# Causal attention with a routed feed-forward: probability blocks transposed from contiguous keys, rotation in the projections' PSUM banks, seven shared banks

### What is the reference?

```python
xn = layernorm(x)                                   # x: (1, 2048, 256)
q, gate, k, v = split(xn @ w_qkv.T)                 # 16 heads of q and gate, 4 of k and v, D = 128
q = rope(layernorm(q) * q_norm_w + q_norm_b)        # each head over its 128 columns
k = rope(layernorm(k) * k_norm_w + k_norm_b)
scores = q @ k.T / sqrt(128), causal                # each k, v head serves 4 q heads
out = (softmax(scores) @ v) * sigmoid(gate) @ w_o.T
ffn = sum over the top 2 of 8 experts of prob * (relu(xn @ w_fc[e]) ** 2 @ w_proj[e])
return x + out + ffn                                # all in float32
```

### What does the change do?

The fold reads 32 neighbouring keys for each square where it read every fourth key. A unit then comes out with other blocks on each partition, so the spill is written by four transfers of 32 partitions that put the blocks in place, and the fetch reads each partition's 4 KB in one piece. The rotation's products and sums, which were written to `t_same` in SBUF, are written in place over the projections in their PSUM banks `Q` and `KV`; these banks stay taken until the rotation is over. The variance is formed on GpSimd from the sum of squares, with the factor D moved into the norm's weights. The two banks for TensorE's transposes join the five shared ones. All orders of steps and of banks are new.

```diff
@@ -29,7 +29,7 @@
 LN_EPS = 1e-5
 QK_EPS = 1e-6
 MASKED = -3.0e38
-NBANK = 5
+NBANK = 7
 PT_RING = 3
 UNIT = 4
 UNITS = {t: t // UNIT for t in range(8, T)}
@@ -55,7 +55,7 @@
 ROUTE_PARTS = ((0, E), (E, E + E * E), (E + E * E, E + E * E + NSLOT), (E + E * E + NSLOT, 2 * E + E * E + NSLOT))
 ROUTE_CONSTS = ROUTE_PARTS[-1][1]
 
-FREED_BY = {"Q": "q_take", "KV": "v_lo", "G": "tanh", "QT": "q_lo", "KT": "k_lo", "OUT": "out_add",
+FREED_BY = {"Q": "rope_b", "KV": "rope_b", "turn_probs": "p_lo", "G": "tanh", "QT": "q_lo", "KT": "k_lo", "OUT": "out_add",
             "scores": "exp", "H": "hid_lo", "Y": "y_take", "XS": "xs_lo", "XT": "xT_lo", "L": "logit_copy",
             "LT": "route", "RANK": "pos"}
 
@@ -78,90 +78,93 @@
 }
 
 ORDERS = {
-    "pe": ("ABAEEAABBBBFCBBEGGEBEBJJJJKFKEGGFLJJJFJCKCEKCGGELCJJJLJKC...
...
-    "dve": ("BGCHGGBHDGBBBAKJCJCDDIDDCCJDGLLJKDDPPPJPJDQQLLMPPPJJEPJM...
...
+    "pe": ("ABAAAEBEBEFBFEGGBJJJCCJCKECKELGGFJJBBELECJJGGKFKEBBCLJJJC...
...
+    "dve": ("BCGHHGBGAGBDCIDDKJJCJBLLDBPPPDJJPKJMEEQCQLLJJKPPDDJPPCQQ...
...
 }
 
-BANKS = ("01234012340213421340240240340134010431243014301324031243012...
...
+BANKS = ("01234560246132610263016345260352650320143234200142012045601...
...
 
 
 
@@ -422,7 +425,7 @@
         for step in engine:
             total[step[0]] = total.get(step[0], 0) + 1
             number[step] = total[step[0]]
-    fill = {step: n + 1 for n, step in enumerate(bank_of)}
+    fill = {step: n + 1 for n, step in enumerate(step for step in bank_of if step[0] != "turn_probs")}
 
     with ExitStack() as ctx:
         def sb(name, shape, dt=F32):
@@ -509,6 +512,7 @@
         variance = sb("variance", [P, HG + 1])
         rstd = sb("rstd", [P, HG + 1])
         minus_half = sb("minus_half", [P, HG + 1])
+        least_variance = sb("least_variance", [P, HG + 1])
         neg_chunk_max = sb("neg_chunk_max", [P, 2, 2, 4])
         neg_max = sb("neg_max", [P, 2, 2])
         chunk_sum = sb("chunk_sum", [P, 2, HG, 4])
@@ -546,7 +550,6 @@
 
 
         banks = [ctx.enter_context(nc.psum_tensor(f"bank{b}", [P, CHUNK], F32)) for b in range(NBANK)]
-        pt_bank = [ctx.enter_context(nc.psum_tensor(f"pt_bank{b}", [P, CHUNK], F32)) for b in range(2)]
         o_bank = ctx.enter_context(nc.psum_tensor("o_bank", [P, CHUNK], F32))
 
         def bank(*step):
@@ -602,8 +605,9 @@
 
 
         freed_by = {
...
+            "turn_probs": lambda g, t, p, i: (pt_lo_done, number["p_lo", g, t, p, i]),
             "G": lambda g, t, q: (gate_done, g * T + t + q + 1),
             "QT": lambda g, t: (qk_lo_done, 2 * (g * T + t) + 1),
             "KT": lambda g, t: (qk_lo_done, 2 * (g * T + t) + 2),
@@ -816,16 +820,17 @@
 
                         old = units[n - KEPT_UNITS]
                         w.wait_ge(fetched[land_slot[old]], 16 * (land_use[old] + 1))
-                    sp.dma_start(kept_units[n % KEPT_UNITS], folded[:, fold_places[slot]].rearrange("p j b h c -> p (j b h c)"))\
-                        .then_inc(spilled[slot], 16)
+                    kept = kept_units[n % KEPT_UNITS].rearrange("(j r) (i n) -> i r j n", r=32, i=4)
+                    for i in range(4):
+                        sp.dma_start(kept[i], folded[32 * i:32 * i + 32, fold_places[slot]].rearrange("p j b h c -> p j (b h c)"))\
+                            .then_inc(spilled[slot], 16)
                 elif kind == "fetch":
                     n, slot, before = unit_number[a], land_slot[a], land_before[a]
-                    w.wait_ge(spilled[fold_slot[a]], 16 * (fold_use[a] + 1))
+                    w.wait_ge(spilled[fold_slot[a]], 64 * (fold_use[a] + 1))
                     if before is not None:
 
                         w.wait_ge(pvd_done, number["pvd", *before, 1])
-                    kept = kept_units[n % KEPT_UNITS].rearrange("p n -> (p n)").rearrange("(i k n) -> k i n", i=4, k=P)
-                    sp.dma_start(folded[:, land_places[slot]].rearrange("p i b h c -> p i (b h c)"), kept)\
+                    sp.dma_start(folded[:, land_places[slot]].rearrange("p i b h c -> p (i b h c)"), kept_units[n % KEPT_UNITS])\
                         .then_inc(fetched[slot], 16)
                 elif kind == "xs_load":
                     m = a[0]
@@ -879,6 +884,7 @@
                 if kind == "pool_consts":
                     pool.memset(minus_half[:], -0.5).then_inc(pool_consts, 1)
                     pool.memset(ones_b[:], 1.0).then_inc(pool_consts, 1)
+                    pool.memset(least_variance[:], D * QK_EPS)
                     pool.memset(sel_b[:, T * E:(T + 1) * E], 0.0).then_inc(pool_consts, 1)
                     pool.memset(mask[:, 0:CHUNK - P], 0.0).then_inc(pool_consts, 1)
                 elif kind == "x_rstd":
@@ -892,9 +898,10 @@
                         .then_inc(rstd_x_done, 1)
                 elif kind == "ln_tables":
                     w.wait_ge(tables_in, 16)
-                    pool.tensor_scalar(ln_w[:, 0, :], ln_w[:, 0, :], -(D ** -0.5), None, ALU.mult).then_inc(pool_consts, 1)
+                    pool.tensor_scalar(ln_w[:, 0, :], ln_w[:, 0, :], -1.0, None, ALU.mult).then_inc(pool_consts, 1)
+                    pool.tensor_scalar(ln_w[:, 1, :], ln_w[:, 1, :], D ** 0.5, None, ALU.mult).then_inc(pool_consts, 1)
                     pool.tensor_scalar(ln_b[:, 0, :], ln_b[:, 0, :], -(D ** -0.5), None, ALU.mult).then_inc(pool_consts, 1)
-                    w.wait_ge(pool_consts, 6)
+                    w.wait_ge(pool_consts, 7)
                     for full, swapped in ((ln_w, ln_ws), (ln_b, ln_bs)):
                         pool.tensor_scalar(swapped[:, :, 0:64], full[:, :, 64:128], -1.0, None, ALU.mult)
                         pool.tensor_scalar(swapped[:, :, 64:128], full[:, :, 0:64], 1.0, None, ALU.mult)\
@@ -904,7 +911,7 @@
                     n = g * T + t
                     cos_t = angles[:, t % 2, 0:1, :].to_broadcast([P, 4, D // 2])
                     sin_t = angles[:, t % 2, 1:2, :].to_broadcast([P, 4, D // 2])
-                    w.wait_ge(pool_consts, 8)
+                    w.wait_ge(pool_consts, 9)
                     w.wait_ge(angles_in[t % 2], 16 * (n // 2 + 1))
 
                     w.wait_ge(same_done, n)
@@ -933,6 +940,9 @@
                 elif kind == "rstd":
                     g, t = a
                     n = g * T + t
+                    w.wait_ge(sumsq_done, n + 1)
+                    w.wait_ge(pool_consts, 9)
+                    pool.tensor_tensor(variance[:], sumsq[:], least_variance[:], ALU.add).then_inc(variance_done, 1)
                     w.wait_ge(variance_done, n + 1)
 
                     w.wait_ge(rotated_done, n)
@@ -1102,7 +1112,7 @@
                     w.wait_ge(pt_filled, n)
 
                     w.wait_ge(pv_done, n - PT_RING)
-                    act.activation(pT_hi[:, n % PT_RING, 0:width], pt_bank[n % 2][:, 0:width], ACT.Copy)\
+                    act.activation(pT_hi[:, n % PT_RING, 0:width], bank("turn_probs", *a)[:, 0:width], ACT.Copy)\
                         .then_inc(pt_hi_done, 1)
                 elif kind == "d_hi":
                     half, slot = a[4], land_slot[a[:4]]
@@ -1306,24 +1316,19 @@
                     g, t = a
                     n = g * T + t
                     w.wait_ge(qkv_read, 3 * n + 2)
+                    w.wait_ge(variance_done, n)
                     dve.tensor_reduce(sumsq[:], squares[:], AX.X, ALU.add).then_inc(sumsq_done, 1)
-                    w.wait_ge(sumsq_done, n + 1)
-                    if n:
-
-                        w.wait_ge(rstd_done, n)
-                    dve.tensor_scalar(variance[:], sumsq[:], 1.0 / D, QK_EPS, ALU.mult, ALU.add)\
-                        .then_inc(variance_done, 1)
                 elif kind == "same":
                     g, t = a
                     n = g * T + t
                     wait_tables(w, g, t)
                     w.wait_ge(qkv_read, 3 * n + 2)
 
-                    w.wait_ge(rotated_done, n)
-                    w.wait_ge(sumsq_done, n + 1)
-                    dve.tensor_tensor(t_same[:, HG, :], qk_raw[:, HG, :], rotary(g, t)[:, 0, 1, :], ALU.mult)
-                    dve.tensor_tensor(t_same[:, 0:HG, :], qk_raw[:, 0:HG, :],
-                                      rotary(g, t)[:, 0, 0:1, :].to_broadcast([P, HG, D]), ALU.mult).then_inc(same_done, 1)
+                    w.wait_ge(qkv_read, 3 * n + 3)
+                    k_rows, q_rows = bank("KV", g, t)[:, 0:D], bank("Q", g, t)[:].rearrange("p (h d) -> p h d", d=D)
+                    dve.tensor_tensor(k_rows, k_rows, rotary(g, t)[:, 0, 1, :], ALU.mult)
+                    dve.tensor_tensor(q_rows, q_rows, rotary(g, t)[:, 0, 0:1, :].to_broadcast([P, HG, D]), ALU.mult)\
+                        .then_inc(same_done, 1)
                 elif kind == "v_lo":
                     g, t = a
                     w.wait_ge(qkv_read, 3 * (g * T + t) + 3)
@@ -1334,11 +1339,15 @@
                     n = g * T + t
                     w.wait_ge(swap_done, n + 1)
```

(86 more changed lines are left out.)

87 lines of the change are left out of this document (22 added, 65 removed).

### What does the profiler show before the change?

The page is one execution under the profiler, slowest core; times in us unless marked ns, Lnnn a source line. Parts: engine busy times, 40 slices in busy tenths (PEclk is TensorE's granted clock), DMA queues, the critical chain, the costliest instruction groups (busy, mean ns, idle before and its releaser), DMA issues.

```text
span 1671.0 us, 28771 instructions
## 1 busy us (share of the span) xinstructions
PE 1439.2 (86%) x9659; PEld 1284.2 (77%) x9659; DVE 1546.4 (93%) x3037; ACT 1067.5 (64%) x2761; POOL 905.0 (54%) x887
## 2 busy tenths in 40 slices
...
GB/s 217 210 69 73 167 200 201 218 228 226 139 72 79 75 215 197 207 222 188 254 130 70 71 106 212 202 195 223 196 231 116 72 89 139 214 163 205 191 216 212
DMA packets 179732, 280.25 MB, mean 168 GB/s; under 512 B 20608, under 2 KB 128640, under 8 KB 179392
## 3 DMA queue, kind: packets, MB, share of 16 engines
...
## 4 chain that ended last, share of the span: by engine, by line
DVE 61%; PE 18%; issue 7%; POOL 5%; DMA 4%; ACT 4%; SPq 0%; DVEq 0%; ACTq 0%; POOLq 0%
DVE folded L1400 14%; PE bank L1478 10%; DVE neg_chunk_max L1377 10%; DVE t_same L1341 7%; PE o_bank L1478 5%; DVE bank L1374 4%; DVE pT_lo L1391 4%; DVE t_same L1337 3%; DVE t_same L1325 2%; DVE oT L1419 2%; POOL landed_lo L951 2%; ACT probs L1095 2%; PE pt_bank L1568 2%; DVE sumsq L1309 2%; DVE ogT_lo L1423 1%
## 5 line engine op out<-in xcount | busy, mean ns | idle before, releaser
L951 POOL TENSOR_TENSOR landed_lo<-folded,dT_hi 128x512 fp32r<-128x512 f32 x320 | 426.2, 1343 | 314.0 <-ACT dT_hi L1113 312.6
L1095 ACT ACTIVATE probs<-bank,neg_max 128x512 f32<-128x512 f32 (+3 forms) x640 | 394.3, 624 | 190.2 <-DVE neg_max L1384 122.3
L1400 DVE STREAM_TRANSPOSE folded<-probs 128x512 f32<-128x512 f32 x320 | 340.8, 1095 | 4.3 <-ACT probs L1095 4.1
L1478 PE MATMUL bank<-kT_hi,qT_hi 128*128 128x512 f32 (+3 forms) x640 | 251.2, 393 | 70.5 <-ACT probs L1095 39.6
L1113 ACT ACTIVATE dT_hi<-folded 128x512 fp32r<-128x512 f32 x320 | 199.1, 635 | 110.0 <-PE o_bank L1478 90.5
L1377 DVE TENSOR_REDUCE neg_chunk_max<-bank 128x1 f32<-128x512 f32 (+1 forms) x384 | 238.5, 642 | 7.7 <-PE bank L1478 6.0
L1478 PE MATMUL bank<-kT_lo,qT_hi 128*128 128x512 f32 (+3 forms) x640 | 234.6, 367 | 0.0
L1478 PE MATMUL bank<-kT_hi,qT_lo 128*128 128x512 f32 (+3 forms) x640 | 234.4, 366 | 0.0
L1478 PE MATMUL o_bank<-dT_hi,v_hi 128*128 128x256 f32 x640 | 196.7, 307 | 22.7 <-POOL landed_lo L951 18.0
L1478 PEld LDWEIGHTS bank<-kT_hi,qT_hi 128*128 128x128 f32 x640 | 123.3, 193 | 107.2 <-ACT probs L1095 56.5
L946 POOL TENSOR_TENSOR oT<-oT,inv_rows 128x512 f32<-128x512 f32 (+1 forms) x65 | 101.1, 1556 | 184.4 <-ACT oT L1121 145.6
...
## 6 DMA issues: line engine op xcount, KB each, us to landing
kept_units<-folded SPq DMA_DIRECT2D x160, 512.0 KB, 3.3
folded<-kept_units SPq DMA_DIRECT2D x160, 512.0 KB, 4.4
...
```

Source lines behind the costliest of these rows:

```text
L951: pool.tensor_tensor(halved(landed_lo[:, slot], half), halved(folded[:, slot], half), dT_hi[:, m % HI_SLOTS].bitcast(F32).rearrange("p i b ...
L1095: act.activation(probs[:, u, h % 2, first:first + width], bank("scores", g, t, h, c)[:, 0:width], ACT.Exp, bias=neg_max[:, u, h % 2:h % 2 ...
L1400: dve.transpose(folded[:, fold_places[slot], :, :, hh, :], probs[:, p, hh, k * UNIT * P:(k + 1) * UNIT * P] .rearrange("p (b r j) -> p j b ...
L1478: ins = pe.matmul(out_ap, s, m, start=(start and done == 1), stop=(stop and done == last))
```

### What were the times without the change?

| | before |
|---|---|
| median of three runs | 1672.54 us (1666.8 to 1673.92) |
| profiled execution | 1672.85 us, span 1671.0 us, mean granted TensorE clock 0.971 |
| TensorE matmuls busy | 1439.2 us, 86% |
| VectorE busy | 1546.4 us, 93% |
| ScalarE busy | 1067.5 us, 64% |
| GpSimd busy | 905.0 us, 54% |
| chain that ended last, by engine | VectorE 61%, TensorE 18%, issue 7%, GpSimd 5%, DMA 4%, ScalarE 4% |
| spill and fetch transfers | 160 each of 512 KB, 3.3 and 4.4 us to landing |

### What was expected?

VectorE, the pacesetter at 1546.41 us, would lose some 225 us (fold 150, rotation 50, variance 25.0), reaching about 1320 us. TensorE's 1439.15 us would then bound the kernel: 1439 / 0.94 = 1530 us, range 1480 to 1590 us.

### Faster or slower?

New time over old: 0.897, so faster.

The kernel after takes 1499.75 us (median, 1491.36 to 1502.92), the kernel before beside it 1670.77 us (1666.8 to 1673.92). The ratio is 0.897, with a 95% interval of 0.8926 to 0.9013: 171 us less.

What follows compares the result with a forecast made beforehand.

Steps and rivals of the forecast that it cites:

- VectorE sets the pace: Over the span before the change, VectorE is busy 1546.41 of 1671 us; it should fall by some 225 to about 1320 us.
- The fold's transpose: VectorE's 128x512 transpose in the fold falls from 1095 ns to 600 to 650 ns, removing about 150 us.
- An all-SBUF scaled addition: In VectorE's rotation, 128-element additions take 494 and 578 ns in SBUF, about 300 ns from PSUM: another 50 us.
- The products and the addition: On VectorE, these gain about as much as their splitting costs.
- The variance's 25.0 us: The variance step, 25.0 us on VectorE, goes to GpSimd.
- TensorE's 1439 us: TensorE's matmul work stays unchanged at 1439.15 us and becomes the longest; with five to seven per cent waits, about 1530 us.
- The longer hold on the banks: Projections' PSUM banks are held until the rotation is over; this should mostly hide behind the other tiles.
- The spill's four transfers: The spill's transfers of 32 partitions should mostly hide behind the other tiles.
- the way to a slower kernel: Folds wait for late transfers while held banks keep scores from starting: about 1700 us; chance of over 0.5% slower 0.03.

### Why was the prediction right, and which of its steps missed?

The main cause of the 171 us is that two kinds of VectorE's work became shorter: the fold's transpose and the rotation. With the fold's old stride put back alone, the new kernel's ratio to the old goes from 0.897 to 0.9373 (68 us); with the rotation put back into SBUF alone, to 0.9422 (76 us); with both, to 0.9925, so that new orders, seven banks, four transfers and the variance on GpSimd are worth 0.75% (13 us) by themselves. Added one after the other, the fold's new reading in the old kernel gives 65 us, these four things then 30 us, and the rotation in PSUM the last 76 us. The prediction of 1530 us, in 1480 to 1590 us, had this direction and nearly this size; 1499.75 us is 30 us below its centre.

- *VectorE sets the pace, and will come down by some 225 us to about 1320 us.* It came down by 235.5 us to 1310.9 us. The fold gave 21 us less than forecast and the products and the addition 22 us more; that the two cancel is luck.
- *The fold's transpose will take 600 to 650 ns and give about 150 us.* It took 690 ns and gave 128.8 us. The stride is the cause: that one line alone, in the old kernel, moved the transpose from 1095 to 689 ns and the time to 1613.18 us. The Trainium skill, SBUF — State Buffer, section "Door 1: The DMA port swizzle", says that SBUF has lines of 16 bytes and that each access that crosses to a new line pays a penalty; the old read took a new 16 bytes for each element, and the trace agrees with 1095 against 690 ns. The same note puts the stride that is free at four float32; at a stride of four this transpose took 405 ns more, so here it was not free, and the measurement decides.
- *An all-SBUF scaled addition takes 494 to 578 ns and one from PSUM about 300, worth 50 us.* It took 344 ns and gave 58.9 us, but the reading of the mean was wrong: an input in PSUM is not faster in itself. The median is the same, 346 and 343 ns; before, 50 of 320 took 0.5 to 3.352 us, each beside an operation of GpSimd on SBUF and ending 145 to 158 ns after one, and with an input in PSUM none took over 0.355 us, though 167 ran beside such an operation. The Trainium skill, SBUF — State Buffer, section "Who interferes with whom", says that a VectorE instruction with two SBUF inputs contends with a GpSimd instruction that reads SBUF, over ports that one of them holds alone, and that the order of issue decides which one blocks; the trace agrees with those 50 against none, and with 27 additions that began before GpSimd's operation and took no more than 0.353 us. Two of the 50 fit less simply: they began 0.59 and 0.66 us ahead of the subtractions that they outlasted, while GpSimd was issuing an indirect transfer.
- *The products and the addition gain what their splitting costs.* They gained 21.9 us: the products went from 84.1 us (33.6 + 20.6 for the heads, 19.5 + 10.4 for the key) to 63.0 us (27.6 + 16.5, 11.8 + 7.1), and the addition from 63.9 to 63.1 us (44.2 + 18.9), split in two as it is. The products' medians moved little (702 and 706 to 690 ns for the heads, 286 to 291 ns for the key); what went was their longest cases, of up to 2.711 us before and 0.695 us after.
- *The variance's 25.0 us leave VectorE.* They did, and GpSimd takes 14.0 us for it.
- *TensorE's 1439 us then bounds the time, 1439 / 0.94 = 1530 us.* This step missed, in its first number. TensorE is indeed the busiest engine now, with 93% of the span, close to the 94% assumed, but its busy time was no fixed amount of work: with the same 9659 matmuls it fell to 1393.9 us. The granted clock, 0.985 against 0.971, accounts for an estimated 20 us of that (1439.2 x 0.971 / 0.985 = 1418.7 us). What makes the rest is not shown: busy time times granted clock is 1397 us in the kernel before, 1384 to 1393 us in six other variants of the two kernels and 1373 us in the kernel after. Nor is TensorE the only bound: with needless sums that made VectorE 67.5 us busier, and TensorE still at 91%, the time rose by 40 us.
- *The longer hold on the banks is hidden.* As far as was tried: with the rotation in SBUF, holding the banks to its end or freeing them when read gives ratios of 0.9422 and 0.9421, equal to within some 10 us. With the rotation in PSUM the banks cannot be freed earlier, and no run shows it.
- *The spill's four transfers mostly hide; the way to a slower kernel is that they land much later and the folds wait for slots.* They landed in 2.8 us (median) where the one transfer took 3.3 us, and VectorE waited 6.7 us in all for them before its folds.

What the prediction did not see is that VectorE's microseconds have different prices. The folds' 127.3 us cost 68 us of time (0.53 each, 0.45 to 0.61 by the intervals of the ratios), needless sums of 67.5 us behind the output's addition cost 40 us (0.60, 0.47 to 0.72), but the rotation's 85.3 us cost 76 us (0.89, 0.76 to 1.02). The rotation stands between a projection and the transposes that all scores of a tile need: with it in SBUF TensorE waited 45.8 us for the rotated heads, without 3.5 us. That the place in the chain is the reason fits the waits and the needless sums, but is not shown: GpSimd is also slower beside the rotation in SBUF (busy for 920.2 against 888.9 us), and no run separates the two.

What stays open is the split between seven banks and new orders, and the cost of the four transfers. ScalarE's wait for fetched units rose from 18.1 to 52.7 us, but no run changed the transfers alone.
